# A transformer stack of nine layers on eight cores: epsilon inside the variance aggregate, unmasked queries with 32-row score matmuls, and other counts of keep-warm matmuls

## Chip, cores and metric

The kernel runs on all 8 cores of one Trainium2 chip (two dies of four cores). The metric is the device time of the slowest core in microseconds (us). Each core works on its own two of the 16 sequences; nothing is exchanged between cores.

## What is computed

The input is x and a context, each 16 sequences of 64 tokens with 128 features. Nine layers follow one another, each adding to x except where noted. In the kernel's names:

```
h = layernorm(x) * g + b            # eps 1e-5
sa0: x += attn(h, h)   causal, 16 heads of 8, rotary positions on q and k
ca0: x += attn(h, ctx) rotary positions
ff0: x += gelu(h @ W1 + b1) @ W2 + b2
ca1: x += attn(h, layernorm(ctx))
ff1: x += silu(x @ W1 + b1) @ W2 + b2          # no norm
ca2: the 10 best-scored tokens of x are replaced by attn(x, ctx)
sa3: x += attn(h, h)
ca3: x += attn(h, layernorm(ctx))
moe: x += mix of 8 experts (gelu), 2 best per token, softmax gates
```

attn is the usual one: scores q.k per head, a softmax over the 64 keys of the sequence, times v, times the output weight.

## The kernel before, in words

A core holds 2 sequences of 64 tokens, so 128 tokens: one 128x128 tile of x. Every layer works on that one tile, so the layers form one long dependent chain; there is no loop over tiles. Each engine has its program written out by hand, layer by layer, and semaphores tie them together. SP issues the loads of x, weights and context in layer order at the start and the store at the end.

**Norm.** VectorE takes `bn_stats` (L484) and `bn_aggr` (L485, gives mean and variance in `moments`), adds epsilon (`var_eps`, L486) and copies the new x from PSUM to `x_sb` (L488). GpSimd raises var_eps to the power -1/2 (`rstd`, L326). VectorE then makes `xhat` (L491). TensorE transposes it (L692), and VectorE scales it to `feat_self` (L495), features on partitions. In ca0 the context is normed in the same way (L575 to L580, L344).

**TensorE meanwhile** puts the residual into the PSUM tile `ps_y` (L678, L680 and L682; they read `x_sb`), so that the layer's output is added to it. For ca0, ca1 and ca3 it also makes keys and values of the context ahead of that (`prepare`).

**Projections and queries.** L713 multiplies feat_self with the weights of q and k into `ps_q` and `ps_k`. A matmul in f32 shows as two passes in the trace, so a count of x2 is one matmul. In sa0 and ca0 VectorE rotates the queries (L501 to L506). In every attention layer it then writes `queries` (L529): the 64 tokens twice, once multiplied with a mask that is 1 for the first half of each strip's features, once for the second half. The 128 features are 2 strips of 64; a strip is 2 halves of 32; a half is 4 slots of 8, one slot a head. The keys are likewise spread over 4 slots with a mask (L334, L375 or L519): for each slot all other features are zero.

**Scores.** For each of the 2 sequences s and 2 strips g one matmul (L801) contracts the strip's 64 rows: its weights are the 128 columns of masked queries (2 halves of 64 tokens), its moving side the 256 columns of keys (4 slots of 64). The result fills one PSUM bank, `ps_s[:, 2s+g]`: a half's 64 tokens on partitions 0 to 63, the other's on 64 to 127. In sa0 a causal term is put there first (L786).

**Softmax.** VectorE takes the row maximum of each bank (L540) and subtracts it in banks 0, 2 and 3 (L546); ScalarE does so in bank 1 (L395). TensorE transposes the shifted scores (L823), ScalarE takes exp (L403), TensorE makes sums and outputs (L837, in column groups of 32), VectorE inverts the sums (L552) and scales (L556), and TensorE applies the output weight (L848).

**Keep-warm matmuls.** `keep_warm` (L666) multiplies zeros into a PSUM area that nobody reads, as often as the table `WARM` says for a layer and a place: `turn` ahead of the wait for xhat, `h` ahead of feat_self, `q` ahead of the queries, `shift01` ahead of the transpose of the scores of sequence 0, strip 1, and so on, `o0` ahead of the first heads_out. They are issued before the wait on TensorE's queue:

```
            def turn(n):
                keep_warm(b["name"], "turn", spare)
                if b["ln"]:
                    pe.wait_ge(xhat_ready, NORMS.index(b["name"]) + 1)
                    nc.tensor.transpose(ps_turn, xhat[:, :], ident[:, :]).then_inc(h_turned, 1)
```

They write 32 partitions from a 128x256 bf16 operand. The feed-forward layers and the experts are L869, L873, L883, L891 and L908.

Of the kernel before, what the change touches and what calls it, by code (L numbers as in the profile page):

```python
# [15 lines left out]
ALU = mybir.AluOpType  # L16
# [6 lines left out]
P = 128  # L23
# [10 lines left out]
HALF_F = EVENS * HD  # L34
FF = 512
# [60 lines left out]
for _n, _w in (("half", HALVES), ("slot", SLOTS), ("causal", SEQ), ("cos", SEQ), ("sin", SEQ), ("ones", 3 * HALF_F),  # L96
# [10 lines left out]
    "sa0": dict(turn=18, h=3, q=7, o0=6),  # L107
    "ca0": dict(turn=5, h=3, q=8, shift00=1, shift01=2, shift10=1, o0=6),
    "ff0": dict(turn=3, h=2),
    "ca1": dict(turn=3, h=3, q=3, shift01=1, shift10=1, o0=6),  # L110
    "ff1": dict(h=2),
    "ca2": dict(turn=3, shift01=1, shift10=1, o0=2),
    "sa3": dict(turn=8, h=3, shift00=1, shift01=2, shift10=1, o0=6),
    "ca3": dict(turn=3, h=3, q=3, shift00=1, shift01=2, shift10=1, o0=6),
    "moe": dict(turn=14, h=3),
# [3 lines left out]
def build(nc, x_in, ctx_in, weights, mlp_w, moe_w1, moe_w2, router_w, cols, rows, identity, tables, out):  # L119
    with ExitStack() as ctx:  # L120
# [28 lines left out]
        stats, moments, var_eps, rstd = sb("stats", [P, 6]), sb("moments", [P, 2]), sb("var_eps", [P, 1]), sb("rstd", [P, 1])  # L149
        cstats, cmoments, cvar_eps, crstd = sb("cstats", [P, 6]), sb("cmoments", [P, 2]), sb("cvar_eps", [P, 1]), sb("crstd", [P, 1])  # L150
# [3 lines left out]
        queries = sb("queries", [P, SEQS_CORE, HALVES, SEQ])  # L154
# [154 lines left out]
        def _(pool):  # L309
# [13 lines left out]
            def inverse_root(l):  # L323

                pool.wait_ge(variance_ready, l + 1)
                pool.tensor_tensor(rstd[:, :], var_eps[:, :], minus_half[:, :], ALU.pow).then_inc(rstd_ready, 1)  # L326
# [17 lines left out]
            pool.tensor_tensor(crstd[:, :], cvar_eps[:, :], minus_half[:, :], ALU.pow).then_inc(ctx_rstd, 1)  # L344
# [119 lines left out]
        def _(dve):  # L464
# [9 lines left out]
            def norm(n):  # L474

                name = LAYERS[n]["name"]
                l = NORMS.index(name)
                if n == 0 or n - 1 == LAYER["ca2"]:
                    wait_x(dve, n)
                    src = x_sb[:, :]  # L480
                else:
                    dve.wait_ge(y_ready, n)
                    src = ps_y[:, 0:D]
                link(v.bn_stats(stats[:, :], src))  # L484
                link(v.bn_aggr(moments[:, :], stats[:, :]))  # L485
                v.tensor_scalar(var_eps[:, :], moments[:, 1:2], LN_EPS, None, ALU.add).then_inc(variance_ready, 1)  # L486
                if n > 0 and LAYERS[n - 1]["name"] in SAVED:
                    v.tensor_copy(x_sb[:, :], ps_y[:, 0:D]).then_inc(x_saved, 1)  # L488
                dve.wait_ge(rstd_ready, l + 1)
                wait_x(dve, n)  # L490
                v.tensor_scalar(xhat[:, :], x_sb[:, :], moments[:, 0:1], rstd[:, :], ALU.subtract, ALU.mult).then_inc(xhat_ready, 1)  # L491

                dve.wait_ge(h_turned, n + 1)
                dve.wait_ge(cols_loaded, 16)
                v.tensor_scalar(feat["self"][:, :], ps_turn, col(name, "g"), col(name, "b"), ALU.mult, ALU.add).then_inc(h_ready, 1)  # L495

            def rope(name, which, ps, parts):
# [8 lines left out]
                return v.tensor_tensor(parts[:, 2], parts[:, 0], parts[:, 1], ALU.add)  # L506

            def rope_keys(name):
                a = ATTNS.index(name)
                dve.wait_ge(k_projected, MADE.index(name) + 1)  # L510
                dve.wait_ge(tables_loaded, 16)
                dve.wait_ge(cols_loaded, 16)
                if a > 0:
                    dve.wait_ge(keys_spread, a)
                rope(name, "k", ps_k, rope_k).then_inc(keys_roped, 1)
# [5 lines left out]
            def place_queries(name):  # L521
                dve.wait_ge(q_projected, ATTNS.index(name) + 1)
                dve.wait_ge(tables_loaded, 16)
                if name in ROPED:
                    link(rope(name, "q", ps_q, rope_q))
                    src = rope_q[:, 2].rearrange("p s q -> p (s q)")
                else:
                    src = ps_q[:, 0:P]
                v.tensor_tensor(queries[:, :, :, :], spread(src, HALVES), mask("half", HALVES), ALU.mult).then_inc(queries_ready, 1)  # L529
# [28 lines left out]
            v.memset(ones_row[:, :], 1.0).then_inc(ones_made, 1)  # L558

# [15 lines left out]
            link(v.bn_stats(cstats[:, :], ctx_sb[:, :]))  # L575
            link(v.bn_aggr(cmoments[:, :], cstats[:, :]))
            v.tensor_scalar(cvar_eps[:, :], cmoments[:, 1:2], LN_EPS, None, ALU.add).then_inc(ctx_variance, 1)
            normalize("ca0")
            dve.wait_ge(ctx_rstd, 1)
            v.tensor_scalar(ctx_hat[:, :], ctx_sb[:, :], cmoments[:, 0:1], crstd[:, :], ALU.subtract, ALU.mult).then_inc(ctx_normed, 1)  # L580
# [78 lines left out]
        def _(pe):  # L659
# [78 lines left out]
            def attention(name):  # L738
# [58 lines left out]
                for s in range(SEQS_CORE):  # L797
                    for g in range(STRIPS):
                        f = slice(g * STRIP_F, (g + 1) * STRIP_F)
                        dst = ps_s[:, s * STRIPS + g, 0:SLOTS * SEQ]  # L800
                        mm(dst, queries[f, s].rearrange("p h q -> p (h q)"), keys[f, a, s].rearrange("p t k -> p (t k)"),  # L801
                           start=not b.get("causal"), stop=True).then_inc(scores_ready, 1)
# [252 lines left out]
```

## Time and profile before

| what | us |
|---|---|
| median of 3 runs | 100.42 (100.22 to 100.53) |
| the profiled execution's own time | 100.34 |
| its span on the slowest core (core 0) | 98.5 |
| spans of all cores | 96.4 to 98.5 |
| TensorE matmul busy, keep-warm included | 90.3 (92%) |
| VectorE / ScalarE / GpSimd busy | 48.6 / 43.7 / 9.6 |
| L666, keep-warm into ps_s, 100 matmuls | 16.7 |
| L666, keep-warm into ps_q, 48 matmuls | 8.5 |

The time of an execution is the span of its slowest core and 1.8 us around it. Busy time of TensorE counts the overlap of successive matmuls once, and their ends are modelled. A line of the order of time reads: start, length, engine, line, operation, output<-inputs, shape (rows*columns of the weights for TensorE), count; in brackets how long the engine had been idle and what released it. PE is TensorE, PEld its weight load, DVE VectorE, ACT ScalarE, POOL GpSimd.

### The profile page before, as it was taken

The page shows a single profiled execution, that of the slowest core. Times are in us where ns is not written, and L with a number is a line of the kernel's source. Part 1 is how long each engine was busy: PE and PEld are TensorE (multiplying, and loading weights), DVE is VectorE, ACT ScalarE, POOL GpSimd, SP SyncE. Part 2 cuts the span into 40 slices and gives each one's busy share as a digit, 9 for nine tenths or more (in the row PEclk, how much of TensorE's full clock was granted, in tenths as well). Part 3 has the DMA queues.
Part 4 walks back from the last instruction along what each step waited for, and adds up shares of the span by engine and source line. Part 5 has one row for each costly group of instructions (what it writes and reads, how often), then busy time and mean ns, then how long its engine had stood idle before and what let it go on. Part 6 is the DMA issues. An engine that isn't in the chain of part 4 may idle for free.

```text
span 98.5 us, 2428 instructions; the slowest of 8 cores (96.4 to 98.5 us)
## 1 busy us (share of the span) xinstructions
PE 90.3 (92%) x988; PEld 66.9 (68%) x988; DVE 48.6 (49%) x164; ACT 43.7 (44%) x130; POOL 9.6 (10%) x20
## 2 busy tenths in 40 slices
PE   6989989998799989999999997799979999999990
PEld 4559747764476855476875784477646759999990
DVE  0338189526964143951178555755365735411221
ACT  1400344200789474591908102442317507888760
POOL 7404004200022020000000020002000020000000
PEclk9999999999999999999999999999999999999999
DMA  2799999999830000000000000000000000000000
GB/s 54 129 262 322 281 251 330 356 293 373 283 160 13 0 3 7 0 0 0 7 0 0 0 7 0 0 0 0 7 0 0 7 3 0 0 0 0 7 0 27
DMA packets 2891, 7.83 MB, mean 79 GB/s; under 512 B 576, under 2 KB 1600, under 8 KB 2624
## 3 DMA queue, kind: packets, MB, share of 16 engines
q1 hardware_dynamic: 2448, 7.50, 25.1%
q10 hardware_dynamic: 432, 0.17, 0.8%
q8 instruction: 8, 0.13, 0.5%
q14 instruction: 3, 0.02, 0.1%
HBM read 7.60 MB, written 0.07 MB: 78 GB/s over the span
## 4 chain that ended last, share of the span: by engine, by line
PE 64%; issue 13%; DVE 13%; DMA 5%; ACT 1%; POOLq 1%; POOL 1%; SPq 0%; DVEq 0%
PE ps_s L891 8%; PE ps_s L823 7%; PE ps_s L837 6%; PE ps_s L666 5%; PE ps_q L666 5%; DMA w_sb<-in_weights 5%; DVE row_max L540 4%; PE ps_q L908 4%; PE ps_k L908 4%; PE ps_s L801 4%; PE ps_y L678 3%; PE ps_y L848 3%; PE ps_q L713 3%; PE ps_s L869 2%; DVE feat_self L495 2%
## 5 line engine op out<-in xcount | busy, mean ns | idle before, releaser
L666 PE MATMUL ps_s<-zeros 128*32 128x256 bf16 x100 | 16.7, 305 | 1.0 <-POOL zeros L318 0.9
L453 ACT ACTIVATE hid_e<-ps_s,cols_sb 128x128 f32<-128x128 f32 x32 | 11.4, 367 | 6.1 <-PE ps_s L891 4.3
L395 ACT ACTIVATE shifted<-ps_s,row_max 128x64 f32<-128x64 f32 x24 | 5.6, 314 | 18.3 <-DVE row_max L540 18.3
L666 PEld LDWEIGHTS ps_s<-zeros 128*32 128x32 bf16 x100 | 9.0, 105 | 5.2 <-POOL zeros L318 0.9
L891 PE MATMUL ps_s<-feat_self,moe_sb 128*128 128x128 f32 x64 | 12.0, 277 | 0.1
L540 DVE TENSOR_REDUCE row_max<-ps_s 128x4 f32<-128x256 f32 x24 | 9.0, 416 | 5.8 <-PE ps_s L801 5.8
L823 PE MATMUL ps_s<-ident,shifted 128*128 128x128 f32 x48 | 9.2, 295 | 2.1 <-DVE shifted L546 1.6
L403 ACT ACTIVATE probs_t<-ps_s 128x256 f32<-128x256 f32 x24 | 8.6, 385 | 2.5 <-PE ps_s L823 2.4
L891 PEld LDWEIGHTS ps_s<-feat_self,moe_sb 128*128 128x128 f32 x64 | 9.5, 192 | 0.4 <-DVE feat_self L495 0.4
L552 DVE RECIPROCAL rden<-ps_s 128x64 f32<-128x64 f32 x12 | 6.7, 558 | 4.6 <-PE ps_s L837 4.3
L363 ACT ACT_TABLE_LOAD x6 | 7.7, 1283 | 2.2 <-issue 2.1
L666 PE MATMUL ps_q<-zeros 128*32 128x256 bf16 x48 | 8.5, 276 | 0.0
L823 PEld LDWEIGHTS ps_s<-ident,shifted 128*128 128x128 f32 x48 | 4.9, 140 | 5.3 <-DVE shifted L546 3.2
L801 PE MATMUL ps_s<-keys,queries 64*128 64x256 f32 x48 | 6.8, 402 | 1.0 <-DVE queries L529 0.9
L326 POOL TENSOR_TENSOR rstd<-var_eps,minus_half 128x1 f32<-128x1 f32 x7 | 3.8, 549 | 33.2 <-DVE var_eps L486 33.2
L546 DVE TENSOR_TENSOR shifted<-ps_s,row_max 128x256 f32<-128x256 f32 x18 | 6.9, 413 | 0.0
L385 ACT COPY values<-ps_h 64x128 f32<-64x128 f32 x4 | 1.0, 259 | 13.2 <-PE ps_h L726 13.1
L908 PE MATMUL ps_q<-moe_sb,hid_e 128*128 128x128 f32 x32 | 6.3, 278 | 0.0
L666 PEld LDWEIGHTS ps_q<-zeros 128*32 128x32 bf16 x48 | 4.1, 96 | 3.1 <-issue 2.7
L801 PEld LDWEIGHTS ps_s<-keys,queries 64*128 64x128 f32 x48 | 4.1, 186 | 2.6 <-DVE queries L529 2.0
L495 DVE TENSOR_SCALAR feat_self<-ps_h,cols_sb 128x128 f32<-128x128 f32 x7 | 2.9, 410 | 5.9 <-PE ps_h L692 4.9
L908 PE MATMUL ps_k<-moe_sb,hid_e 128*128 128x128 f32 x32 | 5.7, 277 | 0.0
(139 smaller groups left out, 136.6 us busy)
## 6 DMA issues: line engine op xcount, KB each, us to landing
moe_sb<-in_moe_w SPq DMA_DIRECT2D x2, 2048.0 KB, 18.9
w_sb<-in_weights SPq DMA_DIRECT2D x5, 256.0 KB, 10.8
mlp_sb<-in_mlp_w SPq DMA_DIRECT2D x2, 512.0 KB, 9.2
w_sb<-in_weights SPq DMA_DIRECT2D x1, 384.0 KB, 6.9
w_sb<-in_weights SPq DMA_DIRECT2D x1, 128.0 KB, 5.1
tables_sb<-in_tables SPq DMA_DIRECT2D x1, 120.0 KB, 5.6
tables_sb<-in_tables SPq DMA_DIRECT2D x1, 99.0 KB, 5.0
ident<-in_identity ACTq DMA_DIRECT2D x1, 64.0 KB, 3.0
```

Source lines behind the costliest of these rows:

```text
L363: nc.scalar.activation(act_junk[0:1, i:i + 1], ones_row[:, 0:1], func)
L403: nc.scalar.activation(probs_t[:, b], turned, ACT.Exp, scale=SCALE).then_inc(probs_ready, 1)
L453: nc.scalar.activation(hid_e[:, e % 2, c, :], ps_s[:, c, 0:P], ACT.Gelu, bias=col("moe", f"f{e}_{c}")).then_inc(expert_active, 1)
L540: v.tensor_reduce(row_max[:, b], scores[b % STRIPS], AX_X, ALU.max, negate=(b == ACT_BANK)).then_inc(row_max_ready, 1)
L546: v.tensor_tensor(shifted[:, b].rearrange("p (t k) -> p t k", t=SLOTS), scores[b % STRIPS], most, ALU.subtract).then_inc(shift_done, 1)
L552: v.reciprocal(rden[:, s], ps_s[:, s * STRIPS, 0:SEQ]).then_inc(den_inverted, 1)
L666: mm(bank[0:BLOCK_F, 0:WARM_N], zeros16[:, :].broadcast_to([P, BLOCK_F]), zeros16[:, :].broadcast_to([P, WARM_N]), start=True, stop=True)
L801: mm(dst, queries[f, s].rearrange("p h q -> p (h q)"), keys[f, a, s].rearrange("p t k -> p (t k)"), start=not b.get("causal"), stop=True). ...
L823: ins = nc.tensor.transpose(ps_s[:, bank, at:at + HALVES * SEQ], shifted[:, bank, j * BLOCK:(j + 1) * BLOCK], ident[:, :])
L837: ins = mm(ps_s[k * BLOCK_F:(k + 1) * BLOCK_F, s * STRIPS + (what is not None), 0:SEQ], cells[:, h * HALF_F:h * HALF_F + BLOCK_F], probs_t ...
L891: mm(ps_s[:, c, 0:P], moe1_sb[:, e, c * P:(c + 1) * P], feat["self"][:, :], start=True, stop=True).then_inc(expert_hidden, 1)
L908: ins = mm(ps_e[e % 2][:, 0:D], hid_e[:, e % 2, c, :], moe2_sb[:, e, c, :], start=(c == 0), stop=(c == CH - 1))
```

## The change

- **Epsilon.** `stats` has a second group of six numbers, set once: count and mean 0, sum of squares 128 times epsilon. `bn_aggr` reads both groups, so that its variance holds epsilon. The add L486 (and L577 for the context) goes, and GpSimd reads `moments` itself. VectorE waits for the aggregate before xhat.
- **Queries.** `queries` has no halves and no mask. In sa0 and ca0 the last add of the rotation writes it; elsewhere it is a copy of the 128x128 in PSUM.
- **Scores.** Each score matmul becomes two, one for each half: 32 rows contracted, 64 columns of weights, the same 256 columns of keys, written to the half's 64 partitions of the same bank.
- **Keep-warm counts.** Other numbers in WARM, 39 fewer in all.

```diff
@@ -32,6 +32,7 @@
 HALF_F = EVENS * HD
+SLOT_F = SLOTS * HD
 FF = 512
...
 EXPERTS = 8
@@ -104,15 +105,15 @@
 WARM = {
-    "sa0": dict(turn=18, h=3, q=7, o0=6),
-    "ca0": dict(turn=5, h=3, q=8, shift00=1, shift01=2, shift10=1, o0=6),
-    "ff0": dict(turn=3, h=2),
-    "ca1": dict(turn=3, h=3, q=3, shift01=1, shift10=1, o0=6),
-    "ff1": dict(h=2),
-    "ca2": dict(turn=3, shift01=1, shift10=1, o0=2),
-    "sa3": dict(turn=8, h=3, shift00=1, shift01=2, shift10=1, o0=6),
-    "ca3": dict(turn=3, h=3, q=3, shift00=1, shift01=2, shift10=1, o0=6),
-    "moe": dict(turn=14, h=3),
+    "sa0": dict(turn=18, h=3, q=3, o0=6),
+    "ca0": dict(turn=3, h=2, q=6, shift00=1, shift01=1, o0=6),
+    "ff0": dict(turn=1, h=2),
+    "ca1": dict(turn=1, h=2, q=2, shift01=1, o0=6),
+    "ff1": dict(h=1),
+    "ca2": dict(turn=1, shift01=1, o0=1),
+    "sa3": dict(turn=5, h=2, shift00=1, shift01=1, o0=6),
+    "ca3": dict(turn=0, h=2, q=2, shift00=1, shift01=1, o0=6),
+    "moe": dict(turn=12, h=2),
 }
...
@@ -146,12 +147,12 @@
         ctx_hat = sb("ctx_hat", [P, D])
-        stats, moments, var_eps, rstd = sb("stats", [P, 6]), sb("moments", [P, 2]), sb("var_eps", [P, 1]), sb("rstd", [P, 1])
-        cstats, cmoments, cvar_eps, crstd = sb("cstats", [P, 6]), sb("cmoments", [P, 2]), sb("cvar_eps", [P, 1]), sb("crstd", [P, 1])
+        stats, moments, rstd = sb("stats", [P, 2, 6]), sb("moments", [P, 2]), sb("rstd", [P, 1])
+        cmoments, crstd = sb("cmoments", [P, 2]), sb("crstd", [P, 1])
...
         rope_q, rope_k = (sb(f"rope_{k}", [P, 3, SEQS_CORE, SEQ]) for k in "qk")
-        queries = sb("queries", [P, SEQS_CORE, HALVES, SEQ])
+        queries = sb("queries", [P, SEQS_CORE, SEQ])
         keys = sb("keys", [P, len(ATTNS), SEQS_CORE, SLOTS, SEQ])
...
         values = sb("values", [P, len(ATTNS), SEQS_CORE * BLOCKS, 3, HALF_F])
@@ -323,7 +324,7 @@
                 pool.wait_ge(variance_ready, l + 1)
-                pool.tensor_tensor(rstd[:, :], var_eps[:, :], minus_half[:, :], ALU.pow).then_inc(rstd_ready, 1)
+                pool.tensor_tensor(rstd[:, :], moments[:, 1:2], minus_half[:, :], ALU.pow).then_inc(rstd_ready, 1)
...
@@ -341,7 +342,7 @@
             pool.wait_ge(ctx_variance, 1)
-            pool.tensor_tensor(crstd[:, :], cvar_eps[:, :], minus_half[:, :], ALU.pow).then_inc(ctx_rstd, 1)
+            pool.tensor_tensor(crstd[:, :], cmoments[:, 1:2], minus_half[:, :], ALU.pow).then_inc(ctx_rstd, 1)
             inverse_root(NORMS.index("ff0"))
...
@@ -481,20 +482,20 @@
                     src = ps_y[:, 0:D]
-                link(v.bn_stats(stats[:, :], src))
-                link(v.bn_aggr(moments[:, :], stats[:, :]))
-                v.tensor_scalar(var_eps[:, :], moments[:, 1:2], LN_EPS, None, ALU.add).then_inc(variance_ready, 1)
+                link(v.bn_stats(stats[:, 0, :], src))
+                v.bn_aggr(moments[:, :], stats[:, :, :].rearrange("p t c -> p (t c)")).then_inc(variance_ready, 1)
                 if n > 0 and LAYERS[n - 1]["name"] in SAVED:
...
                 wait_x(dve, n)
+                dve.wait_ge(variance_ready, l + 1)
                 v.tensor_scalar(xhat[:, :], x_sb[:, :], moments[:, 0:1], rstd[:, :], ALU.subtract, ALU.mult).then_inc(xhat_ready, 1)
...
-            def rope(name, which, ps, parts):
+            def rope(name, which, ps, parts, dst):
...
                 if (name, which) in COLUMN_BIAS:
@@ -503,7 +504,7 @@
                     link(v.tensor_tensor(parts[:, 1], by_seq(ps[:, P:2 * P]), angles("sin"), ALU.mult))
-                return v.tensor_tensor(parts[:, 2], parts[:, 0], parts[:, 1], ALU.add)
+                return v.tensor_tensor(dst, parts[:, 0], parts[:, 1], ALU.add)
...
                 a = ATTNS.index(name)
@@ -512,7 +513,7 @@
                     dve.wait_ge(keys_spread, a)
-                rope(name, "k", ps_k, rope_k).then_inc(keys_roped, 1)
+                rope(name, "k", ps_k, rope_k, rope_k[:, 2]).then_inc(keys_roped, 1)
...
                 dve.wait_ge(k_projected, MADE.index(name) + 1)
@@ -522,11 +523,9 @@
                 if name in ROPED:
-                    link(rope(name, "q", ps_q, rope_q))
-                    src = rope_q[:, 2].rearrange("p s q -> p (s q)")
+                    rope(name, "q", ps_q, rope_q, queries[:, :, :]).then_inc(queries_ready, 1)
                 else:
-                    src = ps_q[:, 0:P]
-                v.tensor_tensor(queries[:, :, :, :], spread(src, HALVES), mask("half", HALVES), ALU.mult).then_inc(queries_ready, 1)
+                    v.tensor_copy(queries[:, :, :], by_seq(ps_q[:, 0:P])).then_inc(queries_ready, 1)
...
@@ -556,6 +555,8 @@
             v.memset(ones_row[:, :], 1.0).then_inc(ones_made, 1)
+            link(v.memset(stats[:, 1, :], 0.0))
+            link(v.memset(stats[:, 1, 2:3], D * LN_EPS))
...
             dve.wait_ge(tables_loaded, 16)
@@ -572,11 +573,11 @@
             dve.wait_ge(ctx_loaded, 16)
-            link(v.bn_stats(cstats[:, :], ctx_sb[:, :]))
-            link(v.bn_aggr(cmoments[:, :], cstats[:, :]))
-            v.tensor_scalar(cvar_eps[:, :], cmoments[:, 1:2], LN_EPS, None, ALU.add).then_inc(ctx_variance, 1)
+            link(v.bn_stats(stats[:, 0, :], ctx_sb[:, :]))
+            v.bn_aggr(cmoments[:, :], stats[:, :, :].rearrange("p t c -> p (t c)")).then_inc(ctx_variance, 1)
             normalize("ca0")
             dve.wait_ge(ctx_rstd, 1)
+            dve.wait_ge(ctx_variance, 1)
             v.tensor_scalar(ctx_hat[:, :], ctx_sb[:, :], cmoments[:, 0:1], crstd[:, :], ALU.subtract, ALU.mult).then_inc(ctx_normed, 1)
...
             norm(LAYER["ff0"])
@@ -796,10 +797,11 @@
                     for g in range(STRIPS):
-                        f = slice(g * STRIP_F, (g + 1) * STRIP_F)
-                        dst = ps_s[:, s * STRIPS + g, 0:SLOTS * SEQ]
-                        mm(dst, queries[f, s].rearrange("p h q -> p (h q)"), keys[f, a, s].rearrange("p t k -> p (t k)"),
-                           start=not b.get("causal"), stop=True).then_inc(scores_ready, 1)
+                        for h in range(HALVES):
+                            f = slice(g * STRIP_F + h * SLOT_F, g * STRIP_F + (h + 1) * SLOT_F)
+                            dst = ps_s[h * SEQ:(h + 1) * SEQ, s * STRIPS + g, 0:SLOTS * SEQ]
+                            ins = mm(dst, queries[f, s], keys[f, a, s].rearrange("p t k -> p (t k)"), start=not b.get("causal"), stop=True)
+                        ins.then_inc(scores_ready, 1)
                 if b.get("topk"):
...
                 if name in TWICE:
```

## Rows read from the trace of the kernel before

**Rows 1.** The page: span, the granted clock by slices, the chain by engine.
```profile
span 98.5 us, 2428 instructions; the slowest of 8 cores (96.4 to 98.5 us)
...
PEclk9999999999999999999999999999999999999999
...
PE 64%; issue 13%; DVE 13%; DMA 5%; ACT 1%; POOLq 1%; POOL 1%; SPq 0%; DVEq 0%
```

**Rows 2.** Order of time on core 0, from sa0 into ca0.
```profile
18.47 0.15 DVE L486 TENSOR_SCALAR var_eps<-moments 128x1 f32<-128x1 f32 x1
18.54 0.28 DVE L488 COPY x_sb<-ps_y 128x128 f32<-128x128 f32 x1
18.70 0.55 POOL L326 TENSOR_TENSOR rstd<-var_eps,minus_half 128x1 f32<-128x1 f32 x1 [1.62 <-DVE var_eps L486]
...
18.97 0.46 PE L678 MATMUL ps_y<-rows_sb,ident 128*128 128x128 f32 x2 [0.22 <-DVE x_sb L488]
...
19.29 0.35 DVE L491 TENSOR_SCALAR xhat<-x_sb,moments,rstd 128x128 f32<-128x128 f32 x1 [0.47 <-POOL rstd L326]
...
19.80 0.73 PE L666 MATMUL ps_s<-zeros 128*32 128x256 bf16 x5
20.46 0.14 PEld L692 LDWEIGHTS ps_h<-ident,xhat 128*128 128x128 f32 x1 [0.21 <-issue]
```

**Rows 3.** Order of time, from ca3 into the experts.
```profile
79.85 0.14 PEld L692 LDWEIGHTS ps_h<-ident,xhat 128*128 128x128 f32 x1 [0.43 <-DVE xhat L491]
```

**Rows 4.** Order of time, from sa3 into ca3.
```profile
69.32 0.39 PE L682 MATMUL ps_y<-w_sb,cols_sb 128*128 128x128 f32 x2
...
69.63 0.50 PE L666 MATMUL ps_s<-zeros 128*32 128x256 bf16 x3
70.07 0.14 PEld L692 LDWEIGHTS ps_h<-ident,xhat 128*128 128x128 f32 x1 [0.21 <-issue]
```

**Rows 5.** Order of time, from ca2 into sa3.
```profile
58.44 0.35 DVE L491 TENSOR_SCALAR xhat<-x_sb,moments,rstd 128x128 f32<-128x128 f32 x1 [0.66 <-POOL rstd L326]
59.01 0.14 PEld L692 LDWEIGHTS ps_h<-ident,xhat 128*128 128x128 f32 x1 [0.21 <-DVE xhat L491]
```

**Rows 6.** Order of time, from ff1 into ca2.
```profile
48.38 0.35 DVE L595 SCALAR_TENSOR_TENSOR feat_self<-ps_h,cols_sb,feat_self 128x128 f32<-128x128 f32 x1 [2.95 <-PE ps_h L873]
...
48.93 0.30 PEld L713 LDWEIGHTS ps_q<-feat_self,w_sb 128*128 128x128 f32 x2 [0.21 <-DVE feat_self L595]
```

**Rows 7.** Order of time, attention of sa0.
```profile
10.97 0.27 ACT L415 COPY feat_ctx<-ps_s 128x128 f32<-128x128 f32 x1
...
11.42 0.61 PE L786 MATMUL ps_s<-causal,ident 128*128 128x256 bf16 x4
...
11.96 1.14 PE L801 MATMUL ps_s<-keys,queries 64*128 64x256 f32 x8
...
17.31 0.47 PE L848 MATMUL ps_y<-w_sb,heads_out 128*64 128x128 f32 x3
```

**Rows 8.** Order of time, attention of ca0.
```profile
22.89 0.43 DVE L529 TENSOR_TENSOR queries<-rope_q,tables_sb 128x256 f32<-128x256 f32 x1
23.37 1.13 PE L801 MATMUL ps_s<-keys,queries 64*128 64x256 f32 x8 [0.38 <-DVE queries L529]
...
28.94 0.57 PE L848 MATMUL ps_y<-w_sb,heads_out 128*64 128x128 f32 x4
```

**Rows 9.** Line L529 alone: duration of one, minimum/median/maximum in ns, starts, form.
```profile
L529 DVE TENSOR_TENSOR queries<-ps_q,tables_sb x4: 414/424/425, 38.3 to 71.4; 128x256 f32<-128x256 f32 x4
```

**Rows 10.** Order of time, TensorE in ca0's scores, window 23.36 to 23.40 us.
```profile
23.37 0.49 PE L801 MATMUL ps_s<-keys,queries 64*128 64x256 f32 x2 [0.38 <-DVE queries L529]
```

**Rows 11.** Line L801 alone, columns as in rows 9.
```profile
L801 PE MATMUL ps_s<-keys,queries x48: 376/376/480, 12.0 to 72.7; 64*128 64x256 f32 x48
```

**Rows 12.** Line L848 alone, columns as in rows 9.
```profile
L848 PE MATMUL ps_y<-w_sb,heads_out x24: 272/298/323, 17.3 to 77.8; 128*64 128x128 f32 x24
```

**Rows 13.** Order of time, TensorE in ca0, window 27.10 to 27.14 us.
```profile
27.11 0.26 PE L837 MATMUL ps_s<-probs_t,tables_sb 128*32 128x64 f32 x4
```

## The prediction

> **What bounds the kernel now.** I read the page first, then the chain of waits, then the order of time around each keep-warm block, and last single lines. The page [rows 1] shows the profiled execution: a span of 98.5 us on the slowest core, 96.4 us on the fastest, all slices at full granted clock. The chain that ended last is 64% TensorE, with DVE far behind. But TensorE's share includes keep-warm matmuls (L666), which compute nothing. The question at each of them is therefore whether TensorE reaches the next real matmul before or after its data is there. I went through all of them in order of time; typical ones are shown.
>
> [Rows 2] are the way from sa0 into ca0. The data chain is var_eps, POOL's rstd, xhat, which ends at 19.64. The transpose L692 starts only at 20.46: TensorE is late, not the data. Its own chain is x_sb copied by 18.82, residual from 18.97, five spare matmuls from 19.80, transpose. So here spare matmuls are on the path, and so is var_eps, but only since it delays the x_sb copy. [Rows 3], into the experts, is the reverse: the transpose's weight load waited 0.43 and was released by xhat; there only the data chain counts. [Rows 4], into ca3: the residual's last pair starts at 69.32 and, a pass later, 69.43; three spares from 69.63; the transpose at 70.07 is released by nothing but TensorE's own order ("issue").
>
> **The change part by part.**
>
> *Keep-warm counts ahead of a transpose.* A spare costs 0.11 us more in a block (five in 0.73 us, of which 0.28 is the last one's length [rows 2]). Going into a block and out of it costs 0.20 instead of 0.11 each [rows 4]. ca0: 5 to 3, 0.23. ff0: 3 to 1, 0.23 (same picture, TensorE late by 0.48). ca1: 3 to 1, 0.23 (same picture as rows 2). ca3: 3 to 0, so the transpose follows the residual directly at 69.54: 0.53. sa3: 8 to 5 takes 0.34 from TensorE; xhat ends 0.23 before L692 [rows 5], and without var_eps it is 0.19 earlier, so both would meet within 0.02: 0.34. moe: 14 to 12, nothing, as the data is last [rows 3]. ca2: 3 to 1 would give 0.23, but feat_self ends at 48.73 and L713 starts at 48.93 [rows 6]; with the 0.05 that a release takes (end of the queries to L801 [rows 8]), 0.145. Sum 1.71.
>
> *Other counts.* The h counts of the attention layers and moe: nothing, since DVE's feat_self releases what follows; ff1 is not covered, 0.12. q of ca0, ca1, ca3: nothing, the queries come later even after the change. q of sa0: seven spares hold L786 until 11.42, while its last input, ACT's copy, is done at 11.24 [rows 7]; with three they end 0.44 earlier and it starts at 11.29: 0.13. o0 of ca2: 0.12. Sum 0.37.
>
> *Shift counts.* sa0 has none of them, so it measures what they cost: from the first score matmul L801 to the first output matmul L848 it takes 5.35 us [rows 7], ca0 5.57 [rows 8], sa3 and ca3 the same 5.57, ca1 5.50. The new counts keep only spares ahead of matmuls whose data comes later (shift00 and one shift01; with one, ca1's second transpose already starts where sa0's does), so the layers should fall to sa0's time: three by 0.22, ca1 and ca2 by 0.16. Sum 0.98. The cover behind it is DVE's and ACT's shifting of the scores; if that were slower than in sa0, less would come.
>
> *Epsilon in the aggregate.* var_eps goes: 0.15 us and 0.035 to its start, 0.19 in all, from seven norms and one of the context. In its place bn_aggr reads 12 numbers instead of 6; no row shows that. var_eps at 1 column took 0.15, the x_sb copy at 128 took 0.28 [rows 2], 0.001 a column; so six more are 0.01 by that pace. I take 0 and keep 0 and 0.05 as ends. Two memsets of the constant part are new; they run before x has landed, when DVE has nothing else. The wait for the aggregate before xhat is long satisfied. It counts in moe (data chain), and in ca0 and ca1, where x_sb is copied earlier: 0.19 each, 0.57; between 0.08 and 0.19 for the two copies, as L488 starts 0.07 after var_eps today; I take the upper end since it then follows the aggregate without a wait. sa0's first norm gains nothing, its consumers wait for DMAs; in ff0 and ca3 TensorE is late for other reasons; sa3 is in the sum above.
>
> *Queries without mask.* In ca0 the 0.43 us multiply with its 0.03 start drops out between the rotation and L801, which it releases [rows 8]: 0.46. In ca1, sa3 and ca3 the 0.42 us multiply [rows 9] becomes a copy of 128x128 out of PSUM, 0.28 us as x_sb's [rows 2]: 0.14 each. In ca2 TensorE is late, in sa0 the causal matmuls are: 0. Sum 0.88. Bounds for a copy: 0.28 and 0.42.
>
> *32-row score matmuls.* Today each product of 64 rows is two passes, and two products in different row halves run at once: two passes start within 0.01 us [rows 10], and eight passes of 0.38 us take 1.13 in all [rows 8]. After, there are twice as many products of 32 rows and 64 columns, four of which touch disjoint rows. If four run at once, the number of turns is the same, and only the first weight load shrinks: the first pass is 480 ns where the weights have 128 columns (376 later), 104 more [rows 10, 11], and 323 against 272, 51 more, where they have 64 [rows 12]. That gives 0.05 a layer, 0.30 in six. That matmuls of different column groups overlap even in one bank is shown by the four of L837 that are in flight together [rows 13]. The other end, one after the other, is a rival below.
>
> A rule speaks against this: the Trainium skill (TensorEngine Tiling, Gotcha 1: PSUM Pressure) says that different row tiles cannot access the same PSUM bank at once, and both halves of a product now write one bank. The Trainium skill (PSUM — Partial Sum Buffer, bank collisions) is narrower: it is the same bank and the same 32-partition quadrant that collide, and here the halves write different partitions. By the first rule the sum would be the rival "halves in turn", by the second it stays.
>
> Sum: 1.71 + 0.37 + 0.98 + 0.57 + 0.88 + 0.30 = 4.81 us. Against the profiled execution's own 100.34 us (span 98.5, 1.8 around it) this gives 95.5; the median of the runs shown is 100.42, so 95.6.
>
> **The rivals.**
>
> *Halves in turn.* If the two halves of a bank cannot run at once, a score bank takes four turns of 0.22 instead of two (eight passes of today in four turns). Its first maximum starts 0.43 later, and as the second bank comes two turns after the first, about 0.1 more follows: 0.5 a layer, 3.0 in six: 98.6. For it: no row shows 32-row tiles. Against it: L801 and L837 each show one half of the pattern at full overlap.
>
> *Everything in turn (slower).* If products of 32x64 do not overlap at all, bank 1 is ready after eight turns instead of two and bank 3 after sixteen instead of four. The last bank is scored at 3.7 us after L801's start instead of 1.1; row maximum, shift, transpose and exp follow, and L848 comes about 1.4 later in each of six layers: 95.6 + 8.4 = 104.0. It turns the change into a loss from 0.75 us a layer on (4.5 over 6).
>
> *The clock falls.* There are 39 spares fewer, and the granted clock could drop to 1.2 GHz after a thin stretch. Passes then take twice their time; a stretch of a few us costs 1 to 2, giving 96.6 to 97.6. Against it: sa0 runs its shift part without spares at full clock, and the stretches in which TensorE waits get shorter, not longer.
>
> *The spares were free.* If my reading of TensorE's lateness is wrong and what follows each block waits for something the trace does not mark, the 2.08 of the first two sums goes: 97.7. Against: the transposes of rows 2 and 4 both start 0.20 after the last spare, and where data is last, the mark says so [rows 3].
>
> **How the numbers follow.** Chances: forecast 0.78, halves in turn 0.08, clock 0.06, spares free 0.04, everything in turn 0.04. The forecast's own range is 94.9 to 96.4 (upper ends of copy and x_sb add 0.6, a wider bn_aggr 0.2; below, 0.6 if DVE's relief helps where I booked nothing). To hold 8 in 10 I reach to the clock's case: 94.8 to 97.5. A measurement of this kernel tells 0.3% from no change, that is 0.3 us. All cases but one are faster by far more: faster 0.95, same 0.01, slower 0.04.
>
> **What would show it.** Right: L692 of ca3 0.11 after the residual's last matmul; L801 to L848 between 5.25 and 5.35 in each layer but ca2; POOL's rstd 0.08 after the aggregate; L801 as four starts together with a first pass near 430 ns; the experts' part from the first L891 to the end unchanged at 17.8. Wrong: the first row maximum more than 0.73 us after L801's start; a slice with less than full clock behind the first layer; a new wait ahead of L692.

## The result, and the profile after

The changed kernel takes 95.28 us (median of 4, 94.26 to 99.92) beside 100.33 (100.22 to 100.53) for the kernel before on the same chip. The ratio is 0.9447, 95% interval 0.9371 to 0.9524, which is 94.78 of 100.33. The forecast was 95.6, and its range began at 94.8, so the time lies 0.02 below the range. Comparisons leave out executions in which a die was disturbed, so a ratio can differ from that of the two medians. Two repetitions on other chips, below, gave 0.9531 and 0.9522, which is 95.7 and 95.6 of 100.42. The profiled execution is one of 94.26 us.

The page after, beside [rows 1]:

```profile
span 92.5 us, 2440 instructions; the slowest of 8 cores (91.6 to 92.5 us)
...
PEclk9999999999999999999999999999999999999999
...
PE 62%; issue 13%; DVE 11%; DMA 6%; ACT 2%; SPq 1%; POOLq 1%; POOL 1%; DVEq 0%
```

The span fell by 6.0, and 6.0 is more than any sum of parts gives (4.81). So the first thing to find was where the other 1.2 lies. I cut each core's span at sa0's first score matmul (L801, now L803): the **start** is all before it, the **body** all behind it.

| | slowest core: start + body | other cores' starts | body on all 8 cores |
|---|---|---|---|
| before | 11.96 + 86.56 = 98.52 | 9.86 to 10.50, one 11.90 | 86.54 to 86.59 |
| after | 10.52 + 81.96 = 92.48 | 9.67 to 10.48 | 81.91 to 81.96 |

The body is a ruler that agrees within 0.05 us between cores: it fell by 4.63, where the terms that lie in it add up to 4.68 (4.81 without the 0.13 of sa0's q). The start of the slowest core fell by 1.4, and the change has almost nothing there. Core 0 of the kernel before was simply late in that execution. Its span and that of core 1, which started at 9.86:

```profile
core 0: 98.5 us, clock 0.998
core 1: 96.4 us, clock 1.000
```

**Into ca0**, order of time on core 4 of the changed kernel, beside [rows 2]:

```profile
16.77 0.21 DVE L486 BATCH_NORM_AGGREGATE moments<-stats 128x2 f32<-128x12 f32 x1
...
16.89 0.24 DVE L488 COPY x_sb<-ps_y 128x128 f32<-128x128 f32 x1
...
17.06 0.55 POOL L327 TENSOR_TENSOR rstd<-moments,minus_half 128x1 f32<-128x1 f32 x1 [1.46 <-DVE moments L486]
...
17.28 0.46 PE L679 MATMUL ps_y<-rows_sb,ident 128*128 128x128 f32 x2
...
17.64 0.34 DVE L492 TENSOR_SCALAR xhat<-x_sb,moments,rstd 128x128 f32<-128x128 f32 x1 [0.51 <-POOL rstd L327]
...
18.11 0.50 PE L667 MATMUL ps_s<-zeros 128*32 128x256 bf16 x3
...
18.54 0.14 PEld L693 LDWEIGHTS ps_h<-ident,xhat 128*128 128x128 f32 x1 [0.21 <-issue]
```

rstd starts 0.08 after the aggregate's end (16.98), as forecast. The transpose is still released by "issue": xhat was ready at 17.98, 0.56 ahead of it. Spares are still on the path here, which the trimmed kernel below uses.

**Into ca3**, beside [rows 4]. All three spares are gone and nothing took their place:

```profile
64.40 0.39 PE L683 MATMUL ps_y<-w_sb,cols_sb 128*128 128x128 f32 x2
...
64.63 0.27 PE L693 MATMUL ps_h<-ident,xhat 128*128 128x128 f32 x1
```

The transpose starts 0.23 after the residual's first pass, so 0.11 after its last, as forecast. It also takes 0.27 instead of 0.33.

**Into sa3 and the experts**, beside [rows 5] and [rows 3], two places where the data is last (the last line is the experts'):

```profile
54.09 0.35 DVE L492 TENSOR_SCALAR xhat<-x_sb,moments,rstd 128x128 f32<-128x128 f32 x1 [0.66 <-POOL rstd L327]
...
54.49 0.14 PEld L693 LDWEIGHTS ps_h<-ident,xhat 128*128 128x128 f32 x1 [0.21 <-DVE xhat L492]
...
73.80 0.14 PEld L693 LDWEIGHTS ps_h<-ident,xhat 128*128 128x128 f32 x1 [0.49 <-DVE xhat L492]
```

In sa3 the weight load now follows xhat (54.44) by 0.05: TensorE and the data meet, as reckoned.

**Queries and scores of ca0**, beside [rows 8], and two single lines beside [rows 9, 11] (minimum/median/maximum in ns, starts, form):

```profile
20.65 0.29 DVE L507 TENSOR_TENSOR queries<-rope_q 128x128 f32<-128x128 f32 x1
21.00 0.21 PEld L803 LDWEIGHTS ps_s<-keys,queries 32*64 32x64 f32 x8 [0.42 <-DVE queries L507]
21.00 0.45 PE L803 MATMUL ps_s<-keys,queries 32*64 32x256 f32 x4
```

```profile
L803 PE MATMUL ps_s<-keys,queries x96: 374/374/425, 10.5 to 67.0; 32*64 32x256 f32 x96
...
L528 DVE COPY queries<-ps_q x4: 280/292/292, 35.0 to 65.9; 128x128 f32<-128x128 f32 x4
```

The rotation's last add now releases the scores itself; four passes are in flight together in 0.45 us; the longest, 425 ns, is the first of a layer, foreseen near 430. Ends of matmuls are modelled, so the length of a pass alone does not tell that four run at once. What tells it is when the first bank of scores is complete, that is, when its row maximum can start. In ca0, first before (score matmuls from 23.37), then after (from 21.00):

```profile
24.10 0.42 DVE L540 TENSOR_REDUCE row_max<-ps_s 128x4 f32<-128x256 f32 x1 [0.79 <-PE ps_s L801]
```

```profile
21.70 0.42 DVE L539 TENSOR_REDUCE row_max<-ps_s 128x4 f32<-128x256 f32 x1 [0.75 <-PE ps_s L803]
```

That is 0.73 us after the first score matmul before and 0.70 after. The sign of halves in turn, more than 0.73, is absent.

### The profile page after: what moved, and what is told of

It reads as the page before. It is cut to its first block, busy times and chain, and to the rows that moved or that the text cites. A ratio compares the mean times of both kernels' runs of the same rounds, so it can differ in the third digit from the quotient of the medians.

```text
span 92.5 us, 2440 instructions; the slowest of 8 cores (91.6 to 92.5 us)
## 1 busy us (share of the span) xinstructions
PE 84.3 (91%) x997; PEld 61.5 (67%) x997; DVE 46.0 (50%) x156; ACT 43.9 (47%) x130; POOL 9.6 (10%) x20
## 4 chain that ended last, share of the span: by engine, by line
PE 62%; issue 13%; DVE 11%; DMA 6%; ACT 2%; SPq 1%; POOLq 1%; POOL 1%; DVEq 0%
PE ps_s L893 8%; PE ps_s L825 8%; PE ps_s L839 6%; DMA w_sb<-in_weights 6%; DVE row_max L539 4%; PE ps_q L910 4%; PE ps_k L910 4%; PE ps_q L667 4%; PE ps_s L803 3%; PE ps_y L679 3%; PE ps_y L850 3%; PE ps_s L871 2%; DVE feat_self L496 2%; PE ps_s L667 2%; PE ps_q L714 2%
## 5 line engine op out<-in xcount | busy, mean ns | idle before, releaser
L667 PE MATMUL ps_s<-zeros 128*32 128x256 bf16 x70 | 13.2, 319 | 0.9 <-POOL zeros L319 0.9
L667 PEld LDWEIGHTS ps_s<-zeros 128*32 128x32 bf16 x70 | 6.5, 109 | 4.6 <-POOL zeros L319 0.9
L803 PE MATMUL ps_s<-keys,queries 32*64 32x256 f32 x96 | 6.6, 387 | 0.6 <-DVE queries L528 0.4
L327 POOL TENSOR_TENSOR rstd<-moments,minus_half 128x1 f32<-128x1 f32 x7 | 3.8, 549 | 30.0 <-DVE moments L486 30.0
L667 PE MATMUL ps_q<-zeros 128*32 128x256 bf16 x39 | 6.7, 275 | 0.0
L839 PE MATMUL ps_s<-probs_t,tables_sb 128*32 128x64 f32 x192 | 5.2, 225 | 0.0
L667 PEld LDWEIGHTS ps_q<-zeros 128*32 128x32 bf16 x39 | 3.5, 96 | 2.4 <-issue 2.0
```

What stands on the lines that cost most here:

```text
L667: mm(bank[0:BLOCK_F, 0:WARM_N], zeros16[:, :].broadcast_to([P, BLOCK_F]), zeros16[:, :].broadcast_to([P, WARM_N]), start=True, stop=True)
L803: ins = mm(dst, queries[f, s], keys[f, a, s].rearrange("p t k -> p (t k)"), start=not b.get("causal"), stop=True)
L839: ins = mm(ps_s[k * BLOCK_F:(k + 1) * BLOCK_F, s * STRIPS + (what is not None), 0:SEQ], cells[:, h * HALF_F:h * HALF_F + BLOCK_F], probs_t ...
```

## The experiments

Three things are read from each kernel: its ratio to the kernel before on the same chip, the bodies of its cores, and their starts. Some cores were granted less than the full clock in the experts' part (the last section); unless they are named, a body is that of the other cores.

**One part at a time.** Four kernels on one chip. The first takes only the new table of keep-warm counts:

```diff
-    "ca0": dict(turn=5, h=3, q=8, shift00=1, shift01=2, shift10=1, o0=6),
...
+    "ca0": dict(turn=3, h=2, q=6, shift00=1, shift01=1, o0=6),
...
```

(and so the other rows of the table, as in the change.)

> Kernel before with the new keep-warm counts alone. Stretch from sa0's first score matmul to the end (the body) was 86.56 us before and 81.93 after on every core. My theory (TensorE was late at these places): the counts give 2.8 of the 4.6, body 83.8: 1.54 ahead of transposes (sa3 only 0.17 without the shorter norm), 0.98 in the shifts, 0.24 in ff1 and ca2. Rival (the spares were free): body 86.5. Rival (clock): a stretch at 1.2 GHz. The start may differ from run to run by 2 us in both.

Ratio 0.9724 (0.9642 to 0.9806), body 83.74 to 83.79 on the six cores at full clock, 2.81 off 86.56 as forecast.

The second takes only the epsilon:

```diff
-                link(v.bn_aggr(moments[:, :], stats[:, :]))
-                v.tensor_scalar(var_eps[:, :], moments[:, 1:2], LN_EPS, None, ALU.add).then_inc(variance_ready, 1)
...
+                v.bn_aggr(moments[:, :], stats[:, :, :].rearrange("p t c -> p (t c)")).then_inc(variance_ready, 1)
```

> Kernel before with epsilon in the aggregate alone. The aggregate takes 0.21 instead of 0.18 us in the changed kernel, so the gain is 0.16 where it counts: ca0, ca1, moe; body 86.1. Rival (it counts in all seven norms): 1.1 less, body 85.4. Rival (TensorE's spares cover it all but in moe): body 86.4.

Ratio 0.996 (0.9902 to 1.0019), body 85.96, 0.60 off, where 0.5 was expected: ca0 and ca1 gave 0.21 each and not 0.16, since the copy of x_sb became shorter too (see below).

The third takes the unmasked queries and the split scores, with the old counts and the old epsilon:

```diff
-                v.tensor_tensor(queries[:, :, :, :], spread(src, HALVES), mask("half", HALVES), ALU.mult).then_inc(queries_ready, 1)
+                    v.tensor_copy(queries[:, :, :], by_seq(ps_q[:, 0:P])).then_inc(queries_ready, 1)
...
+                        for h in range(HALVES):
```

> Kernel before with queries without mask and the split score matmuls, old counts and old epsilon. 0.46 in ca0, 0.14 in ca1, sa3, ca3, and 0.04 a layer from the shorter weight load: body 85.5. Rival (halves take turns, but something else hides it): the first row maximum more than 0.73 after the score matmuls' start.

Ratio 0.995 (0.9886 to 1.0014), body 85.46, 1.10 off. The intervals of these two ratios reach past 1 although their bodies fell by ten times what cores differ by: the totals carry the starts and the clock of the experts' part.

The fourth is the changed kernel again:

> The changed kernel once more, for its start. If the 1.4 us by which its slowest core reached the first scores earlier is the draw of loads and clock, its runs spread from 94.2 to 96 and the kernel before spreads too; body 81.93 on every core with the full clock. If the change itself speeds the start up, all its runs lie near 94.5.

Ratio 0.9531 (0.9458 to 0.9604), body 81.93 to 82.01, and 82.6 to 82.7 on two cores with less clock. Its executions run from 94.22 to 97.45, so the change does not fix the start. The three parts alone add up to 4.51 of its 4.63. Most of the rest is sa3, where the spares alone gave 0.18 and all parts together 0.33: without var_eps xhat is ready earlier, so all three removed spares count.

**Scores alone.** The queries stay masked and doubled, and each product is only cut in two, so that nothing but turns and weight loads can differ:

```diff
-                        mm(dst, queries[f, s].rearrange("p h q -> p (h q)"), keys[f, a, s].rearrange("p t k -> p (t k)"),
...
+                        for h in range(HALVES):
...
+                            ins = mm(dst, queries[f, s, h], keys[f, a, s].rearrange("p t k -> p (t k)"), start=not b.get("causal"), stop=True)
```

> Kernel before with the score matmuls split in halves of 32 rows, and the masked queries kept. All four run at once by my theory: the first row maximum 0.70 us after the first score matmul's start instead of 0.73, body 86.56 less 0.2, 86.35. Halves in turn: the first row maximum at 1.1, body 89. All in turn: body 94.

Ratio 0.9986 (0.9954 to 1.0018), body 86.32 to 86.42: about 0.2 off. Line L803 on its core 0, and the first row maximum of ca0 (score matmuls from 21.55):

```profile
L803 PE MATMUL ps_s<-keys,queries x96: 374/374/425, 10.2 to 70.7; 32*64 32x256 f32 x96
```

```profile
22.25 0.42 DVE L541 TENSOR_REDUCE row_max<-ps_s 128x4 f32<-128x256 f32 x1 [0.75 <-PE ps_s L803]
```

Twice as many passes, the first bank complete after 0.70 us instead of 0.73, and the layers no longer: both rivals "in turn" are out.

**No spares.** The changed kernel with only sa0's turn and h spares left:

```diff
-    "sa0": dict(turn=18, h=3, q=3, o0=6),
+    "sa0": dict(turn=18, h=3),
+    "ca0": dict(),
```

(and so for all the others.)

> The changed kernel without any keep-warm matmul but the 21 at the start. If the clock held without them, every transpose would come with its data and the body would be 80.4 us (81.93 less 1.5). The clock theory: the spares pay for something; then the granted clock falls to 1.2 GHz in some stretch, passes there take twice their time, and the body is longer than 81.9. This prices the rival of the prediction that the clock falls.

Ratio 0.9744 (0.969 to 0.98): it loses 2% on the changed kernel's two repetitions. Body 83.76 to 83.97 on six cores, 81.27 and 82.22 on two, where 80.4 had been possible at a held clock. Core 0: the page's clock; then TensorE in the order of time; then two windows (us; busy us and count of PE, PEld, DVE, ACT, POOL; granted clock, DMA share, GB/s).

```profile
PEclk9999999999999999999999999999999555999999
```

```profile
72.43 0.30 PE L693 MATMUL ps_h<-ident,xhat 128*128 128x128 f32 x1 [1.74 <-DVE xhat L492]
...
73.23 0.58 PE L893 MATMUL ps_s<-feat_self,moe_sb 128*128 128x128 f32 x1 [0.51 <-DVE feat_self L496]
```

```profile
70.00:74.00 4.00, 1.68 (x8) 1.28 (x9) 1.63 (x7) 0.34 (x2) 0.55 (x1) 0.90 0.01 2
74.00:78.00 4.00, 4.00 (x21) 4.00 (x20) 1.70 (x10) 1.93 (x6) 0.00 (x0) 0.50 0.00 0
```

TensorE was busy for 1.68 of the 4 us ahead of the experts and idle for 1.74 in one piece, and the granted clock went to 0.50, which is 1.2 GHz, just where the dense work begins. From the experts' first matmul to the end this core took 21.06 us instead of 17.83. So it went on seven of the eight cores, for 3.4 or 6.8 us; core 5 kept the clock there and lost it at 34.4 us, for 3.4. This is what the spares pay for. Which of them hold the clock is not separated, as all went at once.

**Trimmed.** So the next kernel cuts counts only where the changed kernel's trace shows TensorE later than its data, and keeps the others:

```diff
-    "ca0": dict(turn=3, h=2, q=6, shift00=1, shift01=1, o0=6),
-    "ff0": dict(turn=1, h=2),
-    "ca1": dict(turn=1, h=2, q=2, shift01=1, o0=6),
-    "ff1": dict(h=1),
-    "ca2": dict(turn=1, shift01=1, o0=1),
-    "sa3": dict(turn=5, h=2, shift00=1, shift01=1, o0=6),
+    "ca0": dict(turn=0, h=2, q=6, shift00=1, shift01=1, o0=5),
+    "ff0": dict(turn=0, h=2),
+    "ca1": dict(turn=0, h=2, q=2, shift01=1, o0=5),
+    "ff1": dict(h=0),
+    "ca2": dict(turn=0, shift01=1, o0=0),
+    "sa3": dict(turn=4, h=2, shift00=1, shift01=1, o0=5),
```

(o0 is 5 in sa0 and ca3 too.)

> The changed kernel with the spares taken out only where TensorE is still late by its profile: ca0's three and ff0's, ca1's, ff1's and ca2's one, o0 of 5. By my reading: 0.50 in ca0, 0.31 in ff0, 0.06 in ca1, 0.31 in ff1, 0.2 in ca2, 0.04 in each of five o0; body 80.6. If the clock falls anywhere it is longer than 81.9.

Ratio 0.9399 (0.9373 to 0.9425). Body 80.53 to 80.55 on four cores, 82.1 on the four with less clock. Into ca0, on core 3:

```profile
17.39 0.34 DVE L492 TENSOR_SCALAR xhat<-x_sb,moments,rstd 128x128 f32<-128x128 f32 x1 [0.51 <-POOL rstd L327]
...
17.80 0.33 PE L693 MATMUL ps_h<-ident,xhat 128*128 128x128 f32 x1
```

The transpose now starts 0.07 after xhat's end; in the changed kernel it was 0.56. On another chip the trimmed kernel stood beside the changed one:

> The trimmed kernel again, beside the changed one on the same chip. Cores at full clock have a body of 80.53; those whose clock is 0.81 in the experts have 82.1. If thinner layers bring that clock more often, the median gains less than the body's 1.4; if it is a draw that any kernel has, the median lies 1.4 under that of the changed kernel.

> The changed kernel as the reference of the two before, same chip: body 81.93 at full clock, median near 95.3, spread 94.2 to 97.5 by start and clock.

Trimmed: ratio 0.9382 (0.9361 to 0.9403), body 80.52 to 80.58 on all cores. Changed: ratio 0.9522 (0.9504 to 0.954), median 95.67, body 81.91 to 82.0, and 83.5 on two cores with less clock. Beside the changed kernel the trimmed one has 1.4 us less body, as expected, and a median lower by 1.2 (94.43 and 95.67).

**sa0's q.** The sum has 0.13 for the four spares that q of sa0 loses. They lie in the start, so the body says nothing of them. Put back in the changed kernel:

```diff
-    "sa0": dict(turn=18, h=3, q=3, o0=6),
+    "sa0": dict(turn=18, h=3, q=7, o0=6),
```

> The changed kernel with sa0's seven spares ahead of the causal matmuls put back. The prediction gave the four fewer spares 0.13 us. In the profiles a warm core takes 3.86 us from its first projection to the first score matmul before and 3.84 after, so I now expect 0.02: the spares were hidden behind ScalarE's copy of the context. If the prediction's reading holds, it is 0.13 later here. Body 81.93.

Ratio 0.9547 (0.9523 to 0.9571), body 81.92 to 82.04. The ratio is no measure of so little, and two cores of the profiled execution were late (13.74 and 12.16). With three spares, in the changed kernel, the causal matmul waits for ACT's copy:

```profile
9.58 0.27 ACT L416 COPY feat_ctx<-ps_s 128x128 f32<-128x128 f32 x1
...
9.99 0.60 PE L787 MATMUL ps_s<-causal,ident 128*128 128x256 bf16 x4 [0.33 <-ACT feat_ctx L416]
```

It starts 0.14 after the copy's end, not the 0.05 that I had taken from a release by VectorE. With seven, on core 1 of this kernel, the spares hold it a little longer:

```profile
9.05 0.27 ACT L416 COPY feat_ctx<-ps_s 128x128 f32<-128x128 f32 x1
...
9.52 0.61 PE L787 MATMUL ps_s<-causal,ident 128*128 128x256 bf16 x4
```

That is 0.20. From copy to causal matmul it is 0.14 on all eight cores of every kernel with three spares, and 0.18 to 0.20 with seven on all but three cores, where it is longer. So the four spares gave 0.05: less than the 0.13 of the sum, and more than the 0.02 expected here.

**The late start.** TensorE on core 0 of the kernel before (first score matmul at 11.96), then on core 1 (9.86):

```profile
6.30 0.82 PE L666 MATMUL ps_s<-zeros 128*32 128x256 bf16 x3 [0.99 <-DMA w_sb<-in_weights]
7.05 1.22 PE L713 MATMUL ps_k<-feat_self,w_sb 128*128 128x128 f32 x4
```

```profile
6.00 0.73 PE L713 MATMUL ps_k<-feat_self,w_sb 128*128 128x128 f32 x4
```

The same projection takes 1.22 and 0.73. A pass takes 421 ns instead of 275 in such a stretch, although the granted clock reads 1.00 there on this core. In the kernel without spares, the experts' passes took the same 421 ns where the granted clock was 0.50. Twelve kernels were profiled with the old way into the start (before, after, and ten of these; 96 cores). Nine cores had their first score matmul after 11.2; each had such slow passes until 8.9 to 9.7 (one 12.4), and all other cores had their last by 6.4. On one late core, core 7 of the second trimmed execution (11.84), the granted clock shows it too (windows, columns as above):

```profile
4.00:6.00 2.00, 0.73 (x5) 0.28 (x4) 0.41 (x2) 0.00 (x0) 0.55 (x1) 1.00 0.93 240
6.00:8.00 2.00, 1.79 (x11) 1.50 (x11) 1.18 (x5) 0.00 (x0) 0.00 (x0) 0.74 1.06 252
8.00:10.00 2.00, 2.00 (x16) 1.78 (x15) 1.70 (x5) 0.00 (x0) 1.29 (x2) 0.50 0.91 265
```

TensorE had been busy for 0.73 of the 2 us before. So a late core, by the length of its passes, is one that runs the first projections at 1.2 GHz; the granted clock itself says so on this one of the nine. It is also the only one that had reached the full clock and lost it: on the other eight all 21 spares ahead of the projections took 392 to 421 ns, so there the clock had not yet risen. The theory to try: the idle wait for w_sb, in which TensorE does nothing, keeps the clock down or lets it fall. TensorE is kept busy through that wait, with h of sa0 at 5, in the changed kernel and then in the trimmed one:

```diff
                 if n == 0:
+                    keep_warm(name, "h", spare)
                     pe.wait_ge(w_loaded[name], 16)
-                keep_warm(name, "h", spare)
+                else:
+                    keep_warm(name, "h", spare)
```

> The changed kernel with five spares ahead of the wait for the first weights instead of three behind it. The first score matmul comes between 9.6 and 11.8 us over the cores profiled so far. If the late cores are late because TensorE stood idle at 5 us and got the full clock only at 9, all cores now reach it by 10.6 and the runs spread less. If they are late by the loads or by a draw that idle time has no part in, the spread stays at 2 us. Body 81.93.

Ratio 0.9555 (0.953 to 0.958), starts 10.12 to 10.96, so not all by the 10.6 expected; body 81.93, and 83.5 on two cores with less clock.

> Both edits. By the start theory no core has half-speed passes until 9 us, the first score matmul comes by 11.0 on all, and the runs spread by less than 1 us; the filling costs 0.2 to 0.4 on cores whose loads are early. If the late cores are a draw that filling does not touch, this is 0.3 slower than the trimmed kernel and spreads as it does.

Ratio 0.9346 (0.9275 to 0.9417), starts 9.40 to 10.31; body 80.56, and 81.95 to 82.19 on cores 4 to 7. Its executions spread by 1.3 us (93.15 to 94.49), not by less than 1.

None of these 16 cores was late. At 9 in 96 that comes by chance one time in five ((87/96)^16 = 0.21). The spans of all executions, on record for every core, say more. I call a core late there if its mean granted clock was at least 0.996 and its span more than 11.2 us over its kernel's body. On the two chips that ran the filled kernels, 56 of 303 such cores were late in the kernels with the old way, and 1 of 65 in the filled ones (94.2 us in the changed kernel). So the filling makes the late start rarer, as the theory has it, but does not end it. The totals hardly gain, because in 10 of the 13 filled executions the slowest core was one with a mean granted clock near 0.975, that is, with less clock in the experts' part, which costs about as much as a late start. The one execution without either took 93.15.

## Why the prediction came out where it did

| term | forecast | measured |
|---|---|---|
| spares ahead of transposes | 1.71 | 1.73 |
| h of ff1, o0 of ca2 | 0.24 | 0.22 |
| shift counts | 0.98 | 1.01 |
| epsilon in ca0, ca1, moe | 0.57 | 0.58 |
| queries | 0.88 | 0.86 |
| weight load of the scores | 0.30 | 0.24 |
| sum in the body | 4.68 | 4.64 |
| q of sa0, in the start | 0.13 | 0.05 |

Measured are stretches between the same two instructions in a kernel with one part and in the kernel before (for sa3's spares, in the changed kernel). In ca2 a shift spare and the one of o0 gave 0.27 together, split here as 0.16 and 0.11.

**TensorE late or data late**, the reading that carries most of the sum, held everywhere: ca0, ff0 and ca1 gave 0.22 to 0.23, ca3 0.53 and 0.06 more, as the transpose itself is shorter behind the residual, sa3 0.33, ca2 0.14, and moe's two spares nothing. The shift part of the other attention layers fell to sa0's 5.30, ca2 excepted. From the experts' first matmul to the end it is 17.83, unchanged. The counts alone took 2.81 off, so "the spares were free" is out.

**Epsilon** held in its sum through two misses that cancel. The aggregate of 12 numbers was not free:

```profile
L486 DVE BATCH_NORM_AGGREGATE moments<-stats x7: 208/209/210, 3.3 to 72.5; 128x2 f32<-128x12 f32 x7
```

It took 182 ns before, so 0.03 more, between the ends of 0 and 0.05. But the x_sb copy behind it came out at 0.24, where it had been 0.28. ca0 and ca1 gave 0.21 each, and moe, where only the data chain counts, 0.16.

**Queries** gave 0.45 in ca0 and 0.13 to 0.14 for each copy, whose 0.28 to 0.29 is what the x_sb copy had suggested.

**32-row score matmuls** run four at once. The weight load gave 0.04 a layer and not 0.05. The Trainium skill (TensorEngine Tiling, Gotcha 1: PSUM Pressure) has different row tiles kept from one bank at the same time, which would have been "halves in turn", 3.0 us dearer. The scores-alone kernel shows no such turns: its first bank is complete after 0.70 us. The narrower rule of the Trainium skill (PSUM — Partial Sum Buffer, bank collisions) is the one that the trace agrees with: four passes at once, the two halves of a bank in different quadrants of it.

**The clock falls** was a real mechanism with the wrong place. 39 spares fewer left the granted clock full on all cores of the changed kernel's profiled execution; leaving out nearly all of them brought it down on every core, on seven of them in the experts' part.

**The step that failed** is the one behind the sum: "Against the profiled execution's own 100.34 us (span 98.5, 1.8 around it)". It takes the start of that execution's slowest core, 11.96, for a part of the kernel. It is a draw. Starts ran from 9.4 to 13.7 over all profiled cores, and core 1's 9.86 stood in the trace that I had. With a late core the changed kernel comes to 11.96 + 81.96 + 1.8 = 95.7; without one to 10.52 + 81.96 + 1.8 = 94.3, the profiled execution. The range let the terms of the change vary and the start not, and so began at 94.8; the same sum on a start of 10.5 gives 94.1 (100.34 less 4.81 less 1.46). The measured 94.8 rests on three executions of 94.26, 94.73 and 95.43 us, and only the last had a late core (93.6 us at full clock). That the time fell just outside the range, and not just inside, is luck of that mix.

The two repetitions, at 95.7 and 95.6, confirm the sum less than they seem to. Their slowest cores were late ones or ones with less clock in the experts' part: in the profiled execution of the last repetition it was 10.40 + 83.51 = 93.91 on core 7, a start that was not late and a body 1.6 longer. The prediction has no term for that second draw either.

Three lesser steps failed as well: q of sa0, as above; the weight load of the scores, 0.04 a layer and not 0.05; and "all slices at full granted clock", which I took for full speed, while core 0's projections at 1.22 us said otherwise.

## What to carry to other kernels

A keep-warm matmul costs its 0.11 us only where the trace shows TensorE later than its data: cut it there, place by place, and leave those that fill a wait, since without any of them the clock fell just ahead of the densest stage on seven of eight cores. Where the metric is the slowest of eight cores, cut every core's span at an instruction that ends the loading: the part behind it agreed within 0.05 us here and resolved 0.2 us, which ratios of totals did not. And before a slowest core's span becomes the base of a forecast, compare it with the other cores of the same execution; what differs may be a draw, and then belongs in the range.

## What the runs showed of the hardware that I had not expected

**A third level of the clock.** In the profiled executions of eight of the twelve experiments, though not in those of before and after, some cores were granted 0.81 in the experts' part, which made it 0.4 to 1.65 us longer. The change does not bring it: on the same chips executions of the kernel before have cores at a mean of 0.975 too. In the trimmed and filled kernel, and in the one with queries and scores alone, it was cores 4 to 7. Core 6 of the former, then its core 0 (columns as above):

```profile
78.00:82.00 4.00, 4.00 (x34) 4.00 (x34) 0.70 (x2) 3.07 (x10) 0.00 (x0) 0.89 0.00 0
82.00:86.00 4.00, 4.00 (x32) 4.00 (x31) 0.70 (x2) 2.57 (x8) 0.00 (x0) 0.81 0.00 0
```

```profile
82.00:86.00 4.00, 4.00 (x39) 4.00 (x38) 0.99 (x3) 3.02 (x9) 0.00 (x0) 1.00 0.02 4
```

TensorE is busy throughout on both, with 32 and with 39 matmuls. In other executions it was a pair of cores (4 and 5, 6 and 7) or 0, 1, 4 and 5. The Trainium skill (TensorE: Matmul & The Clock Gate, Part 1) tells of a peak-current limit that takes a whole die to 13/16 once three of its cores run dense matmuls. The 0.81 agrees with it, and so do cores 4 to 7 here; the pairs, with the rest of their die at 1.00, do not. What picks the cores stays open.

**Slow passes under a full granted clock.** A pass took 421 ns instead of 275 in the start of cores whose granted clock reads 1.00, and the same 421 where it reads 0.50. The duration of a repeated instruction tells of the lower clock where the granted clock does not.

**Releases differ by engine.** TensorE started 0.05 us after the end of VectorE's xhat or queries, and 0.14 after the end of ScalarE's copy.
